# The x columns of a node update split by GpSimd, and three fp32r products in place of one fp32 product

### Which function is being tuned?

```python
msg_in = jnp.concatenate([h[src], h[dst], w[:, None]], axis=1)
msg = jax.nn.relu(msg_in @ W1 + b1) @ W2 + b2
agg = jax.ops.segment_max(msg, dst, num_segments=n)
agg = jnp.where((deg > 0)[:, None], agg, 0)
upd_in = jnp.concatenate([h, agg], axis=1)
upd = jax.nn.relu(upd_in @ U1 + c1) @ U2 + c2
out = layernorm(h + upd)
```

### What was edited?

GpSimd gets a second step in the node stage, x_parts, with a lag of 2, behind ewindow_rest. It copies the chunk's x columns to an fp32r tile and subtracts that from the columns to get the low part. VectorE splits the weight u1a once at the start. TensorE waits for the low part and does three fp32r products in place of the fp32 product.

```diff
+        u1a_hi, u1a_lo = sb("u1a_hi", [P, D], F32R), sb("u1a_lo", [P, D], F32R)
...
+        x_hi, x_lo = sb("x_hi", [P, 2, CH], F32R), sb("x_lo", [P, 2, CH], F32R)
...
+                def x_parts(c, slot, parts):
+                    pool.wait_ge(s_x_T_in[slot], landed(c, slot, SLOTS))
+                    if later(c, 2):
+                        pool.nop(nofuse=True)
+                        pool.wait_ge(s_upd_mm, c - 1)
+                    pool.nop(nofuse=True)
+                    pool.tensor_copy(x_hi[:, slot % 2, :], x_T[:, slot, :]).then_inc(s_x_hi, 1)
+                    pool.wait_ge(s_x_hi, c + 1)
+                    pool.nop(nofuse=True)
+                    pool.tensor_tensor(x_lo[:, slot % 2, :], x_T[:, slot, :], x_hi[:, slot % 2, :].bitcast(F32),
+                                       ALU.subtract).then_inc(s_x_lo, 1)
+
-                pipeline(pool, [(1, ewindow_rest)], tail=TAILP)
+                pipeline(pool, [(1, ewindow_rest), (2, x_parts)], tail=TAILP)
...
-            for whole, hi, lo in ((w1a, w1a_hi, w1a_lo), (w1b, w1b_hi, w1b_lo), (w2, w2_hi, w2_lo), (u1b, u1b_hi, u1b_lo)):
+            for whole, hi, lo in ((w1a, w1a_hi, w1a_lo), (w1b, w1b_hi, w1b_lo), (w2, w2_hi, w2_lo), (u1b, u1b_hi, u1b_lo), (u1a, u1a_hi, u1a_lo)):
...
-            pe.wait_ge(s_parts, 4)
+            pe.wait_ge(s_parts, 5)
...
                 def update_1(c, slot, parts):
                     two = slot % 2
                     pe.wait_ge(s_upd, c) if later(c, 1) else pe.wait_ge(s_hid, NC)
-                    pe.wait_ge(s_x_T_in[slot], landed(c, slot, SLOTS))
-                    pe.matmul(hid_ps[:, :], u1a[:, :], x_T[:, slot, :], start=True, stop=False)
+                    pe.wait_ge(s_x_lo, c + 1)
+                    product_3(hid_ps[:, :], u1a_hi, u1a_lo, x_hi[:, two, :], x_lo[:, two, :], False, start=True)
                     pe.wait_ge(s_agg_T, c + 1)
                     product_3(hid_ps[:, :], u1b_hi, u1b_lo, agg_hi[:, two, :], agg_lo[:, two, :], True).then_inc(s_upd_mm, 1)
```

More of the change, by code:

```diff
@@ L181, in gnn_layer @@
         s_t_column = sem("s_t_column")
+        s_x_hi, s_x_lo = sem("s_x_hi"), sem("s_x_lo")
         s_normal, s_enode, s_recip = sem("s_normal"), sem("s_enode"), sem("s_recip")
```

### Where does the old version spend its time?

One profiled execution on the slowest core, in us unless ns is written; L12 is line 12 of the kernel. 1 busy time (PEld: TensorE's weight loads), 2 busy tenths in 40 slices (PEclk: granted clock), 3 DMA queues, 4 the chain that ended last, 5 costly groups with the idle time before them and its releaser, 6 DMA issues.

```text
span 961.0 us, 22248 instructions
## 1 busy us (share of the span) xinstructions
PE 909.1 (95%) x4808; PEld 705.3 (73%) x4808; DVE 842.2 (88%) x2707; ACT 767.4 (80%) x1570; POOL 545.8 (57%) x507
## 2 busy tenths in 40 slices
PE   0799999999999999999999999999999999999996
PEld 0688877877887778777777677777777777777774
DVE  6599999999898999999998788888888888888885
ACT  0478877777687787777777689999999999999997
POOL 7677777777777777777774333333333333333331
PEclk9999999999999999999999999999999999999998
DMA  7677878877777777778878467767777777777772
GB/s 201 176 206 222 224 227 226 227 220 224 206 222 215 219 223 229 227 225 214 231 220 224 146 171 208 207 199 210 203 202 206 204 206 203 209 203 201 209 204 95
DMA packets 216761, 199.28 MB, mean 207 GB/s; under 512 B 19233, under 2 KB 172000, under 8 KB 216730
## 3 DMA queue, kind: packets, MB, share of 16 engines
q1 hardware_dynamic: 187990, 145.23, 53.5%
q0 software_dynamic: 12624, 25.92, 11.5%
q10 hardware_dynamic: 16116, 27.81, 7.7%
HBM read 145.21 MB, written 53.67 MB: 207 GB/s over the span
## 4 chain that ended last, share of the span: by engine, by line
PE 45%; POOL 37%; issue 12%; DMA 2%; DVE 2%; ACT 1%; ACTq 1%; SPq 0%; DVEq 0%
POOL src_rows L301 37%; PE src_ps L925 9%; PE hid_ps L917 9%; PE lo_ps L909 7%; PE hi_ps L909 6%; PE hid_ps L865 3%; PE hid_ps L867 3%; PE hid_ps L866 3%; PE spare_ps L936 1%; PE small_ps L936 1%; PE msg_ps L936 1%; PE row_ps L936 1%; DMA src_rows<-in_x_dram,src_idx 1%; DMA grid_i<-in_dst_grid_dram 0%; DMA w1c<-bias_part 0%
## 5 line engine op out<-in xcount | busy, mean ns | idle before, releaser
L301 POOL DMA_INDIRECT src_rows<-in_x_dram,src_idx x392 | 387.3, 988 | 124.4 <-issue 118.2
L327 POOL TENSOR_TENSOR window_lo<-ewindow,window_hi 128x640 fp32r<-128x640 f32 x98 | 153.0, 1561 | 271.5 <-DVE pick L735 265.6
L686 DVE TENSOR_SCALAR pick<-place,win_row 128x284 fp32r<-128x284 f16 (+4 forms) x490 | 149.8, 370 | 4.8 <-issue 4.8
L735 DVE TENSOR_SCALAR pick<-count,ewin_node 128x264 fp32r<-128x264 f16 (+4 forms) x490 | 139.2, 352 | 1.6 <-PE lo_ps L909 1.2
L514 ACT ACTIVATE hid_hi<-hid_ps 128x512 fp32r<-128x512 f32 x98 | 58.8, 600 | 99.5 <-PE hid_ps L867 99.5
L701 DVE TENSOR_TENSOR_SCAN max_T<-restart,max_T,spare_ps 128x512 f32<-128x512 bf16 x97 | 123.5, 1273 | 11.3 <-ACT spare_ps L520 10.2
L859 PE MATMUL hi_ps<-pick,window_hi 128*128 128x284 f32 (+4 forms) x490 | 131.2, 286 | 0.4 <-DVE window_lo L690 0.4
L909 PE MATMUL hi_ps<-pick,window_hi 128*128 128x264 f32 (+4 forms) x490 | 128.6, 284 | 1.6 <-issue 1.6
L859 PE MATMUL lo_ps<-pick,window_lo 128*128 128x284 f32 (+4 forms) x490 | 128.9, 299 | 0.0
L909 PE MATMUL lo_ps<-pick,window_lo 128*128 128x264 f32 (+4 forms) x490 | 128.0, 294 | 0.0
L925 PE MATMUL src_ps<-hid_T,u 128*128 128x512 f32 x196 | 106.0, 623 | 1.7 <-DVE max_T L742 1.0
(11 more groups left out here) (139 smaller groups left out, 2150.4 us busy)
## 6 DMA issues: line engine op xcount, KB each, us to landing
ewindow<-msg_rows SPq DMA_DIRECT2D x98, 330.0 KB, 3.7
window<-in_x_dram SPq DMA_DIRECT2D x98, 320.0 KB
msg_rows<-max_rows ACTq DMA_DIRECT2D x98, 264.0 KB
x_T<-in_x_cols_dram SPq DMA_DIRECT2D x98, 256.0 KB, 3.0
out_dram<-out_rows SPq DMA_DIRECT2D x97, 256.0 KB, 3.0
place<-place_rows SPq DMA_DIRECT2D x98, 128.0 KB
restart<-restart_rows SPq DMA_DIRECT2D x98, 128.0 KB, 3.4
src_rows<-in_x_dram,src_idx POOLq DMA_INDIRECT x392
```

The lines of the kernel that those rows point to most:

```text
L301: pool.indirect_dma_start(out=src_rows[:, slot, q, :], out_offset=None, in_=x[:, :], in_offset=bass.IndirectOffsetOnAxis(ap=src_idx[:, c, ...
L327: pool.tensor_tensor(window_lo[:, slot % 2, :, :], ewindow[:, slot, :, 0:D], window_hi[:, slot, :, :].bitcast(F32), ALU.subtract).then_inc ...
L686: last = dve.tensor_scalar(pick[:, two, at], place[:, slot, first:end], win_row[:, tile:tile + 1], None, ALU.is_equal)
L735: last = dve.tensor_scalar(pick[:, two, at], count[:, first:end], ewin_node[:, two, tile:tile + 1], None, ALU.is_equal)
```

### How long did it take before?

| what | value |
|---|---|
| time, median of 3 | 965.12 us |
| profiled execution, time and span | 963.2 us, 961.0 us |
| TensorE busy over the span | 909.1 us, 95% |
| VectorE, ScalarE, GpSimd busy | 88%, 80%, 57% |
| granted TensorE clock | 0.993 of full speed |
| node stage, 640 to 740 us: busy TensorE, VectorE, ScalarE, GpSimd | 100.00, 86.82, 92.06, 36.82 us |

### What was expected?

The prediction took a two-turn loop, with TensorE waiting for GpSimd's x parts, to bound the node stage: 4.7 + 2.15 + 0.1 + 1.35 + 1.4 = 9.7 us, 0.65 us more a turn, 64 us over 98 chunks: 1029 us, range 1000 to 1058.

### Did it help?

The edit cost 8.1% of the run time.

The kernel takes 1043.82 us with the change (median of 5 runs, 1040.43 to 1045.66) against 965.12 us before. The ratio is 1.0807, with a 95% interval of 1.0784 to 1.0831: 78.7 us slower. The profiled execution has a span of 1038.4 us, where that of before had 961.0.

What follows compares the result with a forecast made beforehand.

Steps and rivals of the forecast that it cites:

- the forecast one: Node stage, loop of two turns through GpSimd's x parts, TensorE's products and the picks: 9.7 us, 4.85 a turn against 4.2.
- the wait of TensorE for x_lo: Node stage, ahead of update_1: x parts come 2.15 us after the window's subtraction, where there are 0.7; the delay does not hide.
- the picks keep their 1.43 us: VectorE in the node stage: the ten picks of chunk k+1 were counted at 1.4 us in the two-turn loop.
- The way by which the prediction allowed for a faster kernel: Node stage: GpSimd gets ahead, x parts are ready, turn 4.0 us, kernel 947 us; chance of faster by over 0.3%: 0.08.
- The terms of GpSimd: GpSimd's x parts in the node stage: copy 0.6 us, subtraction 1.25, plus 0.3 for semaphore waits, 2.15 together.
- TensorE's saving: TensorE in the node stage: three fp32r products for the fp32 product take 0.2 us off a turn, about 19 over 98 chunks.

### Why the time was right and the cause was not

The main cause of the 78.7 us is that VectorE's fast picks and GpSimd's instructions shut each other out. (The picks are five comparisons a turn that give the one-hot matrix for TensorE; the node column, 128x5, is the small subtraction that they read.) The new subtraction that makes x_lo on GpSimd (1270 ns) lies just where VectorE wants to make the next chunk's node column and picks. With that, the last picks, the window's subtraction, the copy and x_lo form a loop of one turn, 1.43 + 3.53 = 4.96 us in three turns of four and 5.29 in the fourth, 5.04 on average, where TensorE alone had set 4.21. Shown: with TensorE left exactly as before the change and only GpSimd making the parts, the kernel took 1039.19 us against 962.18, with a turn of 5.03 us. And with the parts made one turn earlier and the picks put in a slower form that can run beside GpSimd, it fell from 1037.46 to 1003.36 us.

- The forecast of 1029 us with a range of 1000 to 1058 held the measured 1043.82, and slower was right. 64 us were forecast and 79 came. That the number was near is luck: two loops lie close together, the forecast one (9.7 us for two turns, 4.85 a turn) and the one that set the time (5.04).
- The step that failed: that the wait of TensorE for x_lo sets the turn. The waits of the trace seem to say so too (45.2 us in 59 turns). But with the x parts made ahead of the window's subtraction that wait was gone, and the kernel took 1037.46 us, with a turn of 5.03 us. The wait is a second limit that lies just under the first. With picks in the slow form, so that nothing stood still, and the rest as in the change, the kernel took 1056.10 us, in a loop of 10.39 us for two turns; less the 0.63 us by which these picks are longer that is 4.88 a turn. Had VectorE and GpSimd not excluded each other, that loop would have set the time of the change: by estimate 0.67 us more than 4.21 on 98 turns, 66 us. So with the wait alone removed next to nothing came back (1.7 to 3.4 us, counted from the kernel before that ran beside each, which the noise covers), and with the exclusion alone removed it would be some 16 by this estimate (0.16 us on 98 turns). Each of the two alone would cost most of the loss. With both gone and fast picks nothing was run.
- What the prediction took for granted, and what broke, is that the picks keep their 1.43 us beside a busier GpSimd. Before, GpSimd's one subtraction of 1.56 us (701.23 to 702.79) fell between the picks of two turns, while VectorE made the residual and the statistics out of PSUM, and no pick met it:

```profile
701.23 1.56 POOL L327 TENSOR_TENSOR window_lo<-ewindow,window_hi 128x640 fp32r<-128x640 f32 x1 [2.67 <-DVE pick L735]
...
703.76 1.43 DVE L735 TENSOR_SCALAR pick<-count,ewin_node 128x264 fp32r<-128x264 f16 x5
```

- After, the first pick took 608 ns on average in place of 357, and 1103 in the run that only made the parts.
- The way by which the prediction allowed for a faster kernel failed at the same step. It said that with the parts ready in time the kernel would take 947 us. They were ready when they were made ahead of the window's subtraction, and it took 1037.46.
- The terms of GpSimd were right: 0.61 us for the copy and 1.27 for the subtraction, against 0.6 and 1.25.
- TensorE's saving was half right. Three steps of 0.23 us replace 0.86, nearly the forecast 0.2 us a turn, but with the three products alone, and no parts to make, the kernel gained 9.3 us and not 19: the second layer's product took 1.00 us of the chain a turn and not 0.92.

The Trainium skill has the rule: SBUF — State Buffer, "Who interferes with whom", says that VectorE in a 2-port performance mode contends with GpSimd, and that whichever comes second is fully blocked while the other's instruction lasts. It also lists tensor_scalar, the operation of the picks, among those that can enter such a mode. This trace agrees. With the x parts made ahead of the window's subtraction, a pick started at 706.04, 0.05 us after an x_lo of 1.28 us, and the five picks took 2.45 us in place of 1.43. VectorE's statistics, which read PSUM, ran beside the window's subtraction and kept 275 to 286 ns in the change and in the run that only made the parts (279 to 285 before). The Trainium skill, VectorE: DVE Perf Modes, "Mode 2×_2P", wants the outermost dimension even, or odd and equal in source and destination. With shapes that are neither, a pick went from 0.52 to 1.05 ns a column and no longer stood.

### What carries over to other kernels?

Before work is given to an idle GpSimd, look at which VectorE instructions run in their fast form from SBUF to SBUF (here 0.52 ns a column, where the slow form takes 1.05), and add their time to GpSimd's: here 1.57 + 0.61 + 1.27 us of GpSimd and 1.66 us of picks and node column make 5.11 us, near the measured 5.04. They do not fit side by side in a turn of 4.2 us, though each engine alone has room. An instruction that takes longer than its shape ever took before, and ends where another engine's ends, is a wait that no list of waits shows. And where a loop explains the time, take its wait out before believing it: a second loop may be just as long.

### What did the runs show that was not expected?

- Slower VectorE instructions can make the kernel faster: picks at 1.05 ns a column in place of 0.52 took 34.1 us off the kernel that makes the x parts ahead of the window's subtraction. In the change as it is they added some 12 us (1043.82 to 1056.10), since there the wait for x_lo takes over.
- Even the smallest instruction takes part in the exclusion. The node column, 128x5 elements and 229 ns before, took up to 1.25 us where it met x_lo, and 228 ns in a form that reads 5 x 3 columns and writes 15.
- The order of the steps in GpSimd's turn made no difference to how its instructions follow one another in time. With the x parts first in the turn, x_hi still started 1.49 us after window_lo did (703.75 to 705.24), since a step without a wait moves up behind the last.
